# Projections and attention of a conformer block joined in one program block, with maximum steps ahead of the first scores

**Profile.** How to read it: one execution, slowest core, us unless ns; L and a number is a source line. 1 busy time by engine, 2 the same in 40 slices (tenths; PEclk the granted TensorE clock), 3 DMA queues, 4 the chain that set the end, 5 groups by cost and what they waited for, 6 DMA issues and landing times.

```text
span 927.6 us, 19252 instructions; the slowest of 8 cores (924.3 to 927.6 us)
## 1 busy us (share of the span) xinstructions
PE 855.2 (92%) x7855; PEld 323.5 (35%) x7855; DVE 724.9 (78%) x1034; ACT 613.3 (66%) x1184; POOL 158.5 (17%) x144
## 2 busy tenths in 40 slices
PE   3999999888799999999999999999998998899998
PEld 3543444333433333222222222223334444334333
DVE  2669777637999999998998998977548748877776
ACT  2655566776345777888888888889984377554543
POOL 0499700005600000000000000000000001243443
PEclk9999999999889999999999999999999999999999
DMA  9000000002600000000000000000000000065444
GB/s 208 10 2 1 1 1 1 0 1 65 145 1 2 1 2 2 1 2 1 2 2 1 1 2 1 2 2 1 2 1 1 1 1 1 5 124 126 88 105 77
DMA packets 19161, 23.10 MB, mean 25 GB/s; under 512 B 9920, under 2 KB 16992, under 8 KB 18912
## 3 DMA queue, kind: packets, MB, share of 16 engines
q1 hardware_dynamic: 18272, 19.60, 10.0%
q0 software_dynamic: 512, 1.61, 0.7%
q10 hardware_dynamic: 288, 0.66, 0.2%
HBM read 16.06 MB, written 0.97 MB: 18 GB/s over the span
## 4 chain that ended last, share of the span: by engine, by line
PE 47%; DVE 19%; ACT 5%; issue 1%; POOLq 0%; DVEq 0%; ACTq 0%
DVE pmx L764 14%; PE ps L1038 11%; PE ps L1068 10%; PE ps L752 6%; PE ps L1407 6%; PE ps L1316 5%; PE ps L1536 3%; ACT PR L1113 3%; DVE PR L1497 1%; PE ps L588 1%; ACT PR L1459 1%; PE ps L1374 1%; PE ps L580 1%; PE ps L678 1%; PE ps L1521 1%
## 5 line engine op out<-in xcount | busy, mean ns | idle before, releaser
L1113 ACT ACTIVATE PR<-ps 128x512 f32<-128x512 f32 (+2 forms) x700 | 334.5, 562 | 94.1 <-PE ps L1068 90.9
L764 DVE TENSOR_REDUCE pmx<-ps 128x2 f32<-128x896 f32 x343 | 356.2, 1086 | 31.8 <-PE ps L752 29.1
L1068 PE MATMUL ps<-QB,KB 104*32 104x512 f16 (+2 forms) x2800 | 199.8, 358 | 5.4 <-ACT PR L1113 3.2
L1038 PE MATMUL ps<-PR,V 128*32 128x512 f32 (+2 forms) x1400 | 165.2, 546 | 0.0
L463 DVE TENSOR_TENSOR PR<-PR 128x784 f32<-128x784 f32 x100 | 98.3, 1037 | 33.3 <-ACT PR L549 33.2
L1068 PEld LDWEIGHTS ps<-QB,KB 104*32 104x32 f16 x2800 | 62.4, 95 | 143.2 <-ACT PR L1113 95.9
L549 ACT ACTIVATE PR<-ps 128x784 f32<-128x784 f32 x100 | 75.9, 826 | 53.8 <-PE ps L418 53.3
L752 PE MATMUL ps<-G,hall 64*128 64x448 f16 x560 | 92.1, 358 | 11.8 <-DVE pmx L764 11.6
L1459 ACT ACTIVATE PR<-ps 128x448 f32<-128x448 f32 x112 | 60.8, 544 | 57.2 <-PE ps L1407 55.0
L1741 POOL MEMSET QB<- 112x3584 f16 x1 | 3.1, 3089 | 522.8 <-DVE Z L637 522.8
L1497 DVE TENSOR_TENSOR PR<-PR,ps 128x448 f32<-128x448 f32 x112 | 66.8, 621 | 27.3 <-ACT PR L1459 27.3
(11 more groups left out here) (243 smaller groups left out, 832.8 us busy)
## 6 DMA issues: line engine op xcount, KB each, us to landing
KB<-gate_rows SPq DMA_DIRECT2D x96, 112.0 KB, 4.2
KB<-in_w_e SPq DMA_DIRECT2D x2, 512.0 KB, 9.0
QB<-Z SPq DMA_DIRECT2D x8, 112.0 KB, 3.2
KB<-G SPq DMA_DIRECT2D x8, 112.0 KB, 3.8
xt<-in_x SPq DMA_DIRECT2D x2, 392.0 KB, 7.6
out<-V SPq DMA_DIRECT2D x7, 112.0 KB, 4.4
QB<-Z SPq DMA_DIRECT2D x8, 84.0 KB, 3.6
KB<-G SPq DMA_DIRECT2D x8, 84.0 KB, 3.6
```

The source lines that it names most:

```text
L764: dve.tensor_reduce(pmx[:, 2 * n:2 * n + 2, kc:kc + 1], ps[:, 3 + 2 * (g % 2):5 + 2 * (g % 2), 0:QC], AX.X, ALU.max).then_inc(max_read[g % ...
L1038: mm = pe.matmul(ps[32 * h:32 * h + 32, 7, 0:w], V[:, k, 32 * h:32 * h + 32], PR[:, k % PV_SLOTS, h, 0:w], start=(k == 0), stop=(k == KT - 1))
L1068: mm = pe.matmul(ps[KEY_TILE * q:KEY_TILE * (q + 1), score_bank(i, n), 0:AWIDTHS[i]], KB[0:MROW + MROWS, h, keys], QB[0:MROW + MROWS, h, c ...
L1113: act.activation(PR[:, j % PV_SLOTS, h, 0:AWIDTHS[i]], ps[:, score_bank(i, n), 0:AWIDTHS[i]], ACT.Exp).then_inc(exp_ready, 1)
```

**Timings so far.**

- time, median of 3 (lowest, highest): 932.26 us (931.58, 933.4)
- the profiled execution's own time, and its span: 929.43 us, 927.6 us
- spans of the 8 cores: 924.3 to 927.6 us
- PE busy: 855.2 us (92%)
- DVE busy: 724.9 us (78%)
- ACT busy: 613.3 us (66%)
- POOL busy: 158.5 us (17%)
- chain that ended last: PE 47%, DVE 19%, ACT 5% of the span

**Task.**

```python
def _mhsa(x, a_ng, a_nb, qkv_w, qkv_b, rel_w, out_w, out_b):
    B, T, D = x.shape
    H, hd = rel_w.shape
    h = _ln(x, a_ng, a_nb)
    qkv = (h @ qkv_w.T + qkv_b).reshape(B, T, 3, H, hd)
    q = qkv[:, :, 0].transpose(0, 2, 1, 3)
    k = qkv[:, :, 1].transpose(0, 2, 1, 3)
    v = qkv[:, :, 2].transpose(0, 2, 1, 3)
    scores = jnp.einsum('bhqd,bhkd->bhqk', q, k) * hd ** (-0.5)
    ...
    bias = rel_bias[idx].transpose(2, 0, 1)
    attn = jax.nn.softmax(scores + bias[None], axis=-1)
    o = jnp.einsum('bhqk,bhkd->bhqd', attn, v).transpose(0, 2, 1, 3).reshape(B, T, D)
    return o @ out_w.T + out_b
```

**Patch.** Projections and attention run in one program block, so the engines don't meet between them. The semaphores of the transfers are split by half, and step 24 of chunk 1 and later ones wait for the second half. Steps 0 to 2 of chunk 1 go ahead of the first scores: step 0 ahead of the rows of chunk 0 on both engines, steps 1 and 2 on TensorE after the rows' matmuls; the steps of chunk 1 now use the first 32 rows of QB and KB, the high parts alone, and not all 96 (SCORE_ROWS for MROW). The four copies that make QM move from VectorE to ScalarE, which reads PSUM. The masked copies QP move from VectorE to GpSimd, for 2560 instead of 3136 columns, and start when the last values are projected (v_ready).

```diff
@@ -728,18 +728,25 @@
         def steps_made(m):
             return 4 * m + 2 * (m > 0)
 
+        SCATTERED = [(0, 4), (4, NQC)]
+        LANDED_REST_AT = steps_per_kc(1) * SCATTERED[0][1]
+
         def pe_max_step(pe, m, p):
             g = steps_before(m) + p
             kc, n = divmod(p, steps_per_kc(m))
             keys, bank = slice(QC * kc, QC * (kc + 1)), 3 + 2 * (g % 2)
 
+            if m == 1 and p == LANDED_REST_AT:
+
+                pe.wait_ge(high_landed[1], 16 * 4 * HEADS)
+                pe.wait_ge(low_landed[1], 16 * 2 * HEADS)
             if m == 2 and p == 0:
                 pe.wait_ge(qp_ready, 2)
             pe.wait_ge(max_read[g % 2], g // 2 + 1)
 
             def operands(h, queries):
                 if m == 1:
-                    return QB[0:MROW, h, queries], KB[0:MROW, h, keys]
+                    return QB[0:SCORE_ROWS, h, queries], KB[0:SCORE_ROWS, h, keys]
                 if m:
                     rows = slice(2 * SCORE_ROWS * (h // 2), 2 * SCORE_ROWS * (h // 2 + 1))
                     return QP[rows, h % 2, queries], K4[rows, keys]
@@ -821,16 +828,15 @@
 
         with nc.Block() as block:
             QKBANK, VBANK = [0, 1], [2, 7]
+            BEFORE_ROWS, BEFORE_SCORES = 1, 3
             VGROUPS = (KT + 3) // 4
 
             VALUES_AFTER = [10, 12, 14, 16, 18, 20, 20]
             assert QKBANK[0] != VBANK[(VGROUPS - 1) % 2]
             PER_KC = steps_per_kc(0)
-            SCATTERED = [(0, 4), (4, NQC)]
             assert AWIDTHS[0] <= QC
 
-            @block.tensor
-            def _(pe):
+            def pe_projections(pe):
                 def project(i):
 
                     pe.wait_ge(norm_ready, NCH * LN_A + min((QC * (i + 1) - 1) // CH + 1, NCH))
@@ -872,11 +878,15 @@
                             if step == PER_KC * kc + n:
                                 project_values(g)
 
+                pe.wait_ge(high_landed[0], 16 * 4 * HEADS)
+                for p in range(BEFORE_ROWS):
+                    pe_max_step(pe, 1, p)
                 pe.wait_ge(qk_copied, 2 * NQC)
                 pe_max_rows(pe, 0, QKBANK[0])
-
-            @block.scalar
-            def _(act):
+                for p in range(BEFORE_ROWS, BEFORE_SCORES):
+                    pe_max_step(pe, 1, p)
+
+            def act_projections(act):
                 def copy_values(k):
                     act.wait_ge(v_ready, k + 1)
                     n = min(4, KT - 4 * k)
@@ -915,6 +925,11 @@
                         bank = ps[:, QKBANK[part], 0:QC]
                         act.wait_ge(qk_ready, u + 1)
                         act.activation(HI4[part][:, QC * i:QC * (i + 1)], bank, ACT.Copy).then_inc(qk_hi, 1)
+                        if u == 0:
+                            act.wait_ge(qm_zeroed, 1)
+                            for h in range(HEADS):
+                                rows = slice(SCORE_ROWS * h, SCORE_ROWS * (h + 1))
+                                act.activation(QM[rows, h, :], ps[rows, QKBANK[0], 0:AWIDTHS[0]], ACT.Copy).then_inc(qm_ready, 1)
                         if u >= 4:
 
                             act.wait_ge(low_ready, u - 3)
@@ -923,8 +938,7 @@
                     copy_values(k)
                 act_max_rows(act, 0, QKBANK[0])
 
-            @block.vector
-            def _(dve):
+            def dve_projections(dve):
                 for step in "u0 u1 s1 u2 n0 u3 s3 n1 n2 K1 S1 n3 N0 K3 S3 N1 N2 N3".split():
                     m, what, c = step_of(LN_T, step)
                     if what == "u":
@@ -967,14 +981,11 @@
                                                  par[r, PCOL["cb_mhsa"]:PCOL["cb_mhsa"] + 1], RS[r, hcol(c)], ALU.add, ALU.mult).then_inc(norm_ready if h else feat_ready, 1)
 
 
-                dve.wait_ge(qk_hi, 1)
-                dve.wait_ge(qm_zeroed, 1)
-                for h in range(HEADS):
-                    rows = slice(SCORE_ROWS * h, SCORE_ROWS * (h + 1))
-                    dve.tensor_copy(QM[rows, h, :], Q4[rows, 0:AWIDTHS[0]]).then_inc(qm_ready, 1)
                 for p in range(steps_of(0)):
                     dve_max_step(dve, 0, p)
                 dve_max_of_chunk(dve, 0)
+                for p in range(BEFORE_ROWS):
+                    dve_max_step(dve, 1, p)
                 dve_max_rows(dve, 0)
 
             def scatter(queue, dst, k, src, cols, landed):
@@ -983,31 +994,34 @@
                     queue.dma_start(dst[SCORE_ROWS * k:SCORE_ROWS * (k + 1), h, cols],
                                     src[SCORE_ROWS * h:SCORE_ROWS * (h + 1), cols]).then_inc(landed, 16)
 
-            @block.gpsimd
-            def _(pool):
+            def pool_projections(pool):
                 pool.memset(QM[:, :, :], 0.0).then_inc(qm_zeroed, 1)
                 pool.memset(V[0:KDUP, KT - 1, :], 0.0).then_inc(v_zeroed, 1)
+                for e in range(2):
+                    pool.memset(lone[:, e:e + 1], 0.0).then_inc(lone_set, 1)
+                pool.wait_ge(lone_set, 2)
+                for h in range(HEADS):
+                    pool.memset(lone[SCORE_ROWS * h:SCORE_ROWS * (h + 1), h % 2:h % 2 + 1], 1.0).then_inc(lone_set, 1)
+                pool.wait_ge(lone_set, 2 + HEADS)
                 for u in range(2 * NQC):
                     cols = slice(QC * (u // 2), QC * (u // 2 + 1))
                     pool.wait_ge(qk_hi, u + 1)
                     pool.wait_ge(qk_copied, u + 1)
                     pool.tensor_tensor(LO4[u % 2][:, cols], F4[:, u % 4, :], HI4[u % 2][:, cols], ALU.subtract).then_inc(low_ready, 1)
-                    for first, end in SCATTERED:
+                    for part, (first, end) in enumerate(SCATTERED):
                         if u + 1 == 2 * end:
                             pool.wait_ge(low_ready, 2 * end)
                             for dst, k, src in ((KB, 1, LO4[1]), (QB, 2, LO4[0])):
-                                scatter(pool, dst, k, src, slice(QC * first, QC * end), low_landed)
-
-            @block.sync
-            def _(sp):
-                for first, end in SCATTERED:
+                                scatter(pool, dst, k, src, slice(QC * first, QC * end), low_landed[part])
+
+            def sp_projections(sp):
+                for part, (first, end) in enumerate(SCATTERED):
                     cols = slice(QC * first, QC * end)
                     sp.wait_ge(qk_hi, 2 * end)
-                    for dst, k, src in ((QB, 0, Q4), (KB, 0, K4), (QB, 1, Q4), (KB, 2, K4)):
-                        scatter(sp, dst, k, src, cols, high_landed)
-
-
-        with nc.Block() as block:
+                    for dst, k, src in ((KB, 0, K4), (QB, 0, Q4), (KB, 2, K4), (QB, 1, Q4)):
+                        scatter(sp, dst, k, src, cols, high_landed[part])
+
+
             NEXP = KT * HEADS
             LAG = 3
             LAST = NAC - 1
@@ -1026,6 +1040,8 @@
 
             def ahead(m):
 
+                if m == 1:
+                    return BEFORE_SCORES
                 return steps_of(m - 1) * (KT - turn(m - 2)) // KT if 2 <= m < NAC else 0
 
             def pe_values(pe, i, k):
@@ -1076,6 +1092,8 @@
                 else:
                     m, first, end, k, of = i + 2, 0, ahead(i + 2), len(PARTS) * (j - turn(i)) + part, len(PARTS) * (KT - turn(i))
                 return m, range(first + k * (end - first) // of, first + (k + 1) * (end - first) // of)
+
+            assert steps_at(0, SCATTERED[0][1] * QC // 128 - 1, 0)[1].start >= LANDED_REST_AT
 
             def steps_ahead_of_rows(i):
 
@@ -1112,15 +1130,11 @@
                         act.wait_ge(st_ready, i * NEXP + (n + 1))
                         act.activation(PR[:, j % PV_SLOTS, h, 0:AWIDTHS[i]], ps[:, score_bank(i, n), 0:AWIDTHS[i]], ACT.Exp).then_inc(exp_ready, 1)
 
-            def dve_lone_heads(dve):
+            def pool_lone_heads(pool):
+                pool.wait_ge(v_ready, VGROUPS)
+                cols = slice(AT0[2], T)
                 for e in range(2):
-                    dve.memset(lone[:, e:e + 1], 0.0).then_inc(lone_set, 1)
-                dve.wait_ge(lone_set, 2)
-                for h in range(HEADS):
-                    dve.memset(lone[SCORE_ROWS * h:SCORE_ROWS * (h + 1), h % 2:h % 2 + 1], 1.0).then_inc(lone_set, 1)
-                dve.wait_ge(lone_set, 2 + HEADS)
-                for e in range(2):
-                    dve.tensor_scalar(QP[:, e, :], Q4, lone[:, e:e + 1], None, ALU.mult).then_inc(qp_ready, 1)
+                    pool.tensor_scalar(QP[:, e, cols], Q4[:, cols], lone[:, e:e + 1], None, ALU.mult).then_inc(qp_ready, 1)
 
             def dve_copy(dve, i):
                 dve.wait_ge(o_part, i * KT + (KT + PV_SLOTS))
@@ -1214,8 +1228,9 @@
             DVE_TAIL = "k1 s1 d0 d1 m0 m1 a0 a1 n0 n1 k3 s3 n2 K1 S1 n3 N0 K3 S3 N1 N2 N3".split()
 
             def pe_attention(pe):
-                pe.wait_ge(high_landed, 16 * 4 * HEADS * len(SCATTERED))
-                pe.wait_ge(low_landed, 16 * 2 * HEADS * len(SCATTERED))
+                pe.wait_ge(v_copied, VGROUPS)
```

(13 more changed lines are left out.)

**Effect.** The kernel now needs 3.1% more time.

The change made the kernel slower: 962.43 us (957.03 to 962.82, 4 runs) against 932.03 us (931.58 to 933.4), a ratio of 1.0308 with a 95% interval of 1.0292 to 1.0325. The cores' spans went from 924.3 to 927.6 us up to 952.2 to 960.8 us. Some executions run in a slower state, in which one die has a lower granted clock, so the medians in this text leave out the two that did: one of the seven later ones of the kernel before (1046.34 us), and one of the four of the kernel with 96 rows put back (973.22 us).

What follows compares the result with a forecast made beforehand. VectorE's maximum steps were taken to bound the first attention chunk. Step 1, 5.7 us earlier without the GpSimd stall, would start 5.3 us later with it, taken as plus 4.5 for float16: 936.8 us, between 925.5 and 942.5.

Steps and rivals of the forecast that it cites:

- VectorE sets the pace, and everything later is shifted by the same amount: First attention chunk: VectorE's reductions, 1.04 us each, set the pace; a shift of step 1, before at about 252.4, shifts everything later.
- the prediction's rule: Chunk 1 onward: whatever time step 1's reduction gains or loses, all that comes later gains or loses equally.
- ScalarE makes QM, and 1.6 us come back: Ahead of the first maximum step: QM copies on ScalarE recover 1.6 of the 2.54 us that TensorE waited.
- The masked copies take 6.7 us each, 13.3 both: Seam, GpSimd: two masked copies of 2560 columns, about 6.7 us each, from 244.0 until 257.3.
- that hope: Float16 operands may run a little faster than float32 ones, so 5.3 us later was taken as plus 4.5.
- VectorE's chain ends behind both: Seam: VectorE's chain of chunk 0's maxima waits for GpSimd and finishes behind both masked copies; step 1 starts 5.3 us later.
- its end is 0.4 us behind them: Seam: the chain of chunk 0's maxima finishes at 257.7 us, the masked copies at 257.3.
- the forecast gain ahead of the copies: Before the seam: 1.6 us back from QM on ScalarE, so the last values end at 244.0 instead of 245.57.
- Loss less gain is plus 4.5 us: Whole kernel: step 1 5.3 us later than before with gains counted, taken as plus 4.5 us for float16; slower, chance 0.56.
- The other side, 926.5 us if GpSimd holds nothing: Seam: chain slips between GpSimd operations or is not held, the 5.7 us gain stays, 926.5 us; chance of faster 0.32.

**Why the prediction was right in its direction and wrong in its size.**

The change cost 30.4 us (932.03 to 962.43), where 4.5 were forecast with a range that ended at plus 10.2. The main cause is a detail of the diff to which the prediction gave no cost: the maximum steps of chunk 1 went from 96 rows of the contraction to 32. That alone, put into the kernel before, makes 948.99 us of 931.9; taken back from the changed kernel, it gives 942.15 us. The second cause, the only one forecast, is the stall of VectorE behind GpSimd's masked copies: with the copies delayed until the rows of chunk 0 are written, the changed kernel takes 946.2 us. With both taken back it takes 927.66 us.

**"VectorE sets the pace, and everything later is shifted by the same amount": wrong, and the step that failed.** It was read at the granted clock of before, 1.00 from 260 us on, where VectorE was busy 9.99 of 10 us. The seam lets the clock fall to half (0.53 in the stretch of 249 to 260 us before the change), and its return was taken for granted. In the changed kernel it stayed at 0.50, the 1.2 GHz level, from 249 us to about 330 us. A chunk 1 matmul took 576 ns at the median where the median had been 362, TensorE was busy 10.00 of 10 us, and VectorE made 6 or 7 operations in 10 us where it had made 10. By the prediction's rule the first step of chunk 2 should be as late as step 1 of chunk 1, which was 9.2 us late. It was 29.5 us late (325.4 for 295.9): the stage between the two took 63.8 us where it had taken 43.5, 20.3 us that were not in the sum.

It is the 32 rows that held the clock down, and not the idle time ahead of them. With the copies delayed, TensorE was busy all the time from 249 us on, on 32 rows, and stayed at 0.50 beyond 300 us. With 96 rows and the idle time of 14.50 us left in, it was back at 1.00 about 17 us after the first scores. In all three kernels with 32 rows some of chunk 2's matmuls still took 552 to 554 ns on every core, so on all 24 the clock came back only after chunk 2's steps had begun; with 96 rows none of chunk 2's took over 362. The page "TensorE: Matmul & The Clock Gate" of the Trainium skill, in Part 1 under "What's actually happening", says that activity releases the throttle and that the hardware judges it by how busy the engine has been. The trace agrees for 96 rows. For 32 rows it does not, if busy is read as in a profile: 20.00 busy us in 20.00 brought nothing back. Why 32 rows kept it down was not measured, nor which of the two operands counts.

**"ScalarE makes QM, and 1.6 us come back": wrong.** The first maximum step began at 217.38 us where it had been 217.98, and the last values ended at 245.27 where it had been 245.57. Such differences say nothing here, as the eight cores of one execution spread over more: their first maximum steps began at 214.6 to 218.0 us before (mean 216.9) and at 214.9 to 218.4 after (mean 216.8). In the trace ScalarE's four copies (1.34 us) held up its next copy, for which TensorE waited 1.78 us, and the clock was 0.52 between 214 and 218 us, where it had been 1.00; from 218 to 222 us it was 0.63 and 0.61.

**"The masked copies take 6.7 us each, 13.3 both": right.** They took 6732 and 6754 ns, 13.48 with the gap. The line through the kernel before's GpSimd operations of 64 columns (442 ns) and 392 columns (1260 ns) gives 6.67 us for 2560, and float16 was no faster than their float32. For that hope the forecast had taken 0.8 us off.

**"VectorE's chain ends behind both": right; that its end is 0.4 us behind them: mis-sized.** The chain is the run of short operations that turns the maxima of chunk 0 into its rows. The chain's second operation was held to the end of the first copy (6.47 us) and its third to the end of the second (6.70), so the remaining conversions, step 0 and the rows came behind: step 1 began at 261.61, 2.75 us after the copies' end at 258.86. As the forecast gain ahead of the copies had not come either, step 1 was 9.2 us late and not 5.3. That an operation of VectorE waits for a whole operation of GpSimd agrees with "SBUF — State Buffer" of the Trainium skill, under "Who interferes with whom": whichever issues first holds the port pair that the two share for its whole instruction. It names scalar operations and conversions, where their operands meet certain conditions, as well as operations with two inputs in SBUF. This trace shows it of the first two kinds: the scalar operation took 6.47 us and the conversion 6.70, and 0.17 each with the copies delayed.

**"Loss less gain is plus 4.5 us": too little even for this part.** Held against the same kernel without it, the stall was forecast at 11.0 us at step 1 (5.3 late in place of 5.7 early) and cost 14.5 us (942.15 less 927.66); against the kernel before, the changed kernel with 96 rows was 10.2 us slower, and not 4.5. The rest of the change was forecast to gain 5.7 us and gained 4.3 (931.9 less 927.66). That the two are so close is in part luck: with both causes gone, step 1 came 3.7 us earlier and not 5.7, and the clock, back at about 266 us where it had been back at about 260, took all but 0.8 us of that away on the slowest core by the first step of chunk 2.

**The other side, 926.5 us if GpSimd holds nothing:** that would have needed the 96 rows as well. With both causes gone the kernel took 927.66 us; with the copies out of the way and 32 rows it took 946.2.

The sum: minus 4.3 for the rest of the change, plus 14.5 for the stall, plus 18.5 for the 32 rows (946.2 less 927.66) is plus 28.7 of the 30.4 measured. The remaining 1.7 us are what the two causes cost together beyond what each costs alone. Part of what was measured can hang on falls of the clock far behind the seam. On the slowest core of the changed kernel the stretch behind the last scores took 252.9 us, and 249.9 in the kernel before; another core of the same execution took 248.3, without such falls. No run shows whether the change has a part in that.

**What to carry to other kernels.**

Give a change of a matmul's contraction length a term of its own in the forecast, even where the duration stays the same: the 448 columns took 352 ns with 96 rows and 348 with 32 at the full clock, but only with the 96 rows did the clock come back within the stage. Look at the granted clock after each idle time of TensorE, see which instructions ran when it came back, and test a change of those by itself. Before work is moved to GpSimd, list the short VectorE operations that will run beside it: here two operations of 0.17 us in one chain each waited for a whole GpSimd operation. Start the GpSimd work behind such a chain; here that one added wait was worth 14.5 to 16.2 us.

**What the runs showed of the hardware that was not expected.**

- In the changed kernel the granted clock stood at 0.50 for some 80 us (249 to 330), and in the last 68 of them TensorE was busy almost without a gap, on 32-row steps mixed with scores of 104 rows and values. All eight cores show it. With 96-row steps in their place the clock was back 11 us after the first scores in the kernel before, and 17 us after them in the changed kernel with 96 rows, with the stall and without it, each on its slowest core. Steps of 64 rows, which followed the 32-row ones, came with a clock of 0.95 after 5 us.
- The clock does not fall on every core at the same gap: with both causes taken back it stayed at 1.00 on core 4 and fell to 0.50 on the seven others. That core's span was 919.4 us, the slowest core's 926.7.
- A VectorE operation on 6 columns took 6.47 us beside a GpSimd operation of 6.74 us, and 0.17 us without one.
